# Scores of the second attention: one band of 32 rows per head, row maxima over two PSUM banks or one

### What does this kernel compute?

```python
p = jnp.einsum('bsd,ed->bse', x, Wv) + bv
p = p.reshape(b, s, h, dk).transpose(0, 2, 1, 3)
q = k = v = p
scores = jnp.einsum('bhqd,bhkd->bhqk', q, k) / math.sqrt(dk)
attn = jax.nn.softmax(scores, axis=-1)
out = jnp.einsum('bhqk,bhkd->bhqd', attn, v)
```

### What does the change do?

L is no longer one zero-padded copy per head. L and R have 32 rows per head: 24 of factors, and rows 24 to 31 which in L are ones and in R take the two rows of maxima. A score matmul reads the 26 rows of its head alone, a maxima matmul 24. The slots alternate: a "two" slot makes two blocks (two heads, next to each other in the order) into both banks of PC and reduces both with one VectorE instruction over 128x2x512; a "one" slot makes one block into bank 6. A group has 22 "two", 20 "one" and 2 turn slots, which take bank 6. A slot waits for the reduction two slots back, not three. The rows of L and R are laid out in DRAM (lsc, rsc) by DRAM-to-DRAM transfers in the preparation, and each group loads each of them with one transfer. The ones are written into both for all heads first. The zeroing of L by GpSimd is gone.

```diff
-    MAXIMA = 2 * 4 * HG * (N // TB)
-    CARRY = 16
-    SLOTS, T1, T0 = MAXIMA + 2, CARRY + 3, CARRY + 36
-    PRO, PRO_T0 = MAXIMA - CARRY + 1, 38
+    UNITS = 4 * HG * (N // TB)
+    CYCLE = 22
+    TURN_AT = 1
+    CARRY = 8
+    SLOTS = 2 * CYCLE
+    PRO = 2 * CYCLE - CARRY - 1
-    MR = 3 * HG * DK
+    MR = 3 * DK
...
-        L = [sb("attn1b", f"L{i}", [P, HG, N], R32) for i in range(2)]
+        L = [sb("attn1b", f"L{i}", [P, N], R32) for i in range(2)]
...
+            for scratch in (lsc, rsc):
+                sp.dma_start(scratch[:, MR:32, :], ONE[0:NG * HG, :].unsqueeze(1).to_broadcast([NG * HG, 32 - MR, N])
+                             ).then_inc(sem["ones"], 16)
             def load_lr(g, par):
...
+                for dst, scratch in ((L, lsc), (R, rsc)):
+                    sp.dma_start(dst[par][:].bitcast(F32), scratch[bass.ds(g * HG, HG), :, :].rearrange("h r n -> (h r) n")
+                                 ).then_inc(sem["lr"], 16)
...
             def store_halves(b):
...
+                sp.wait_ge(sem["ph_w"], b * 32 + 48)
+                for scratch, thirds in ((lsc, (phd, phd, pld)), (rsc, (phd, pld, phd))):
+                    for r, third in enumerate(thirds):
+                        sp.dma_start(scratch[bass.ds(b * (P // DK), P // DK), DK * r:DK * r + DK, :],
+                                     third[bass.ds(b * P, P), :].rearrange("(h d) n -> h d n", d=DK)).then_inc(sem["lr_w"], 16)
...
             pool.wait_ge(sem["d_x"], nth_free(0, NT - 1))
-            for t, v in ((L[0], 0.0), (L[1], 0.0), (ONE, 1.0)):
-                pool.memset(t[:].bitcast(F32), v).then_inc(sem["l_zero"], 1)
+            pool.memset(ONE[:], 1.0).then_inc(sem["l_zero"], 1)
...
             def slot(x, idx, g, par):
...
-                    nc.vector.tensor_reduce(MX[gp][:, half, j, c4, h:h + 1], mb, AX.X, ALU.max).then_inc(sem["red"], 1)
...
+                if kind == "two":
+                    nc.vector.tensor_reduce(MX[gp][:, half, u:u + 2], PC[:].rearrange("p (b k) -> p b k", k=TB),
+                                            AX.X, ALU.max).then_inc(sem["red"], 1)
                 else:
+                    nc.vector.tensor_reduce(MX[gp][:, half, u:u + 1], bank(6), AX.X, ALU.max).then_inc(sem["red"], 1)
...
             def scores(g, k, par, pair):
...
                 for jj in range(2):
-                    last = mm((PA, PB)[pair][:, TB * jj:TB * jj + TB], L[par][0:MR + 2 * HG, 2 * pair + jj, P * kc:P * kc + P],
-                              R[par][0:MR + 2 * HG, TB * half:TB * half + TB], start=True, stop=True)
+                    r = slice(32 * (2 * pair + jj), 32 * (2 * pair + jj) + MR + 2)
+                    last = mm((PA, PB)[pair][:, TB * jj:TB * jj + TB], L[par][r, P * kc:P * kc + P],
+                              R[par][r, TB * half:TB * half + TB], start=True, stop=True)
...
             def pslot(x, idx, g, par):
...
-                    pe.wait_ge(sem["red"], nth_free(x, -3))
-                if kind == "max":
...
-                    c, j, h = u // 8, (u % 8) // 2, u % 2
-                    mm(mb, L[gp][0:MR, j, P * c:P * c + P], R[gp][0:MR, TB * h:TB * h + TB],
-                       start=True, stop=True).then_inc(sem["mx"], 1)
...
+                    pe.wait_ge(sem["red"], nth_free(x, -2))
...
+                for v in range(2 if kind == "two" else 1):
+                    c4, h, j = unit_of(u + v)
+                    r = slice(32 * j, 32 * j + MR)
+                    c = 4 * half + c4
+                    last = mm(bank(4 + v if kind == "two" else 6), L[gp][r, P * c:P * c + P],
+                              R[gp][r, TB * h:TB * h + TB], start=True, stop=True)
+                last.then_inc(sem["mx"], 1)
...
-                    cuts = [mine[0:1], mine[1:2], mine[2:-1], mine[max(2, len(mine) - 1):]]
+                    cuts = [mine[0:1], mine[1:2], mine[2:3], mine[3:]]
```

More of the change, by code:

```diff
@@ L64, in build_program @@
     WCH = 4
-    MAXIMA = 2 * 4 * HG * (N // TB)
-    CARRY = 16
-    SLOTS, T1, T0 = MAXIMA + 2, CARRY + 3, CARRY + 36
-    PRO, PRO_T0 = MAXIMA - CARRY + 1, 38
+    UNITS = 4 * HG * (N // TB)
[4 more added lines that the diff above has]
+    PRO = 2 * CYCLE - CARRY - 1
     SLOTS_END = CARRY + 1
+    T1, T0, PRO_T0 = CARRY + TURN_AT, CARRY + CYCLE + TURN_AT, CYCLE - 1 + TURN_AT
     OD_W = ("od_half0", "od_half1")
-    MR = 3 * HG * DK
+    MR = 3 * DK
     AV0 = 17
@@ L84, in build_program @@
         z_std z xt xf xth xtl zt zf zth ztl aff sig bi cs cst cwt qp qs qa qb qr v1p v2p vb1 vb2 v1
-        v2 g0p g1p g0 g1 lkt lk kvp kv st tb att ot0 ot1 og0 og1 yp y y_var y_std yn yw yb xr wu_h
+        v2 g0p g1p g0 g1 lkt lk kvp kv st tb att ot0 ot1 og0 og1 yp y y_var y_std yn yw yb xr lr_w ones wu_h
         wu_l wd_h wd_l up bc silu hf hi lo down yt ytp d_x e_var e_std exn ext exf exth extl lg
@@ L231, in build_program @@
         OSB = [sb("attn1", f"OSB{i}", [P, TB]) for i in range(2)]
-        MX = [sb("attn1", f"MX{i}", [P, 2, HG, 4, 2]) for i in range(2)]
+        MX = [sb("attn1", f"MX{i}", [P, 2, UNITS]) for i in range(2)]
         MN = [sb("attn1", f"MN{i}", [P, 2, HG * 4]) for i in range(2)]
@@ L235, in build_program @@
         ML = [sb("attn1", f"ML{i}", [HG * 4, P], R32) for i in range(2)]
-        ONE = nc.alloc_sbuf_tensor_at("ONE", [P, N], R32, offset=base + 54 * KB + 32 * KB)
+        ONE = sb("attn1b", "ONE", [P, N])
         F1 = E1 * 2 * P
@@ L266, in build_program @@
         pld = nc.dram_tensor("pld", [NG * 32, N], F32)
+        lsc = nc.dram_tensor("lsc", [NG * HG, 32, N], F32)
+        rsc = nc.dram_tensor("rsc", [NG * HG, 32, N], F32)
         od = nc.dram_tensor("od", [NG * HG, 32, N], F32)
@@ L290, in wd_units, with first_unit, unit_of @@
             return slice(PAIRS // WCH * c, PAIRS // WCH * (c + 1))
+        def first_unit(pos):
+            return 0 if pos == 0 else 3 * (pos // 2) + (-1 if pos % 2 == 0 else 1)
+        def unit_of(u):
+            return u // (HG * (N // TB)), u // HG % (N // TB), u % HG
         def seq_of(at):
@@ L296, in seq_of @@
             if kind == "pro":
[L297 to L308, removed]
+                cycle = idx + (idx >= TURN_AT)
+                half, pos, ahead = cycle // CYCLE, cycle % CYCLE, 0
+            elif idx < CARRY:
+                half, pos, ahead = 1, CYCLE - CARRY + idx, 0
+            elif kind == "end":
+                return "turn", 1, 0, 0
+            else:
+                half, pos, ahead = (idx - CARRY) // CYCLE, (idx - CARRY) % CYCLE, 1
+            if pos == TURN_AT:
+                return ("turn", 1, 0, ahead - 1) if half == 0 else ("turn", 0, 0, ahead)
+            return ("two" if pos % 2 == 0 else "one"), half, first_unit(pos), ahead
         def nth(n=0, c=0):
@@ L369, in _ @@
             sp.dma_start(B2R[:], a["b2"]).then_inc(sem["w2_in"], 16)
[L370 to L375, removed]
+            sp.wait_ge(sem["l_zero"], nth(0, 0))
+            for scratch in (lsc, rsc):
+                sp.dma_start(scratch[:, MR:32, :], ONE[0:NG * HG, :].unsqueeze(1).to_broadcast([NG * HG, 32 - MR, N])
+                             ).then_inc(sem["ones"], 16)
             def load_lr(g, par):
[L378 to L383, removed]
+                for dst, scratch in ((L, lsc), (R, rsc)):
+                    sp.dma_start(dst[par][:].bitcast(F32), scratch[bass.ds(g * HG, HG), :, :].rearrange("h r n -> (h r) n")
+                                 ).then_inc(sem["lr"], 16)
             def store_halves(b):
@@ L389, in store_halves @@
                 sp.dma_start(pld[bass.ds(b * P, P), :], PL[:].bitcast(F32)).then_inc(sem["ph_w"], 16)
+                sp.wait_ge(sem["ph_w"], b * 32 + 48)
[3 more added lines that the diff above has]
+                                     third[bass.ds(b * P, P), :].rearrange("(h d) n -> h d n", d=DK)).then_inc(sem["lr_w"], 16)
             store_halves(0)
-            sp.wait_ge(sem["ph_w"], 32 + 16)
+            sp.wait_ge(sem["ones"], 32)
+            sp.wait_ge(sem["lr_w"], 96)
             load_lr(0, 0)
@@ L395, in _ @@
                 store_halves(i + 1)
-            sp.wait_ge(sem["ph_w"], 32 * B + 16)
+            sp.wait_ge(sem["lr_w"], 96 * B)
             sp.wait_ge(sem["gs"], nth(0, B - 1))
@@ L405, in maxima @@
                 sp.wait_ge(sem["m_w"], e * 32 + 96)
-                sp.dma_start(R[par][MR:MR + 2 * HG, TB * half:TB * half + TB].bitcast(F32),
-                             md[half][par].rearrange("x j q -> (x j) q")).then_inc(sem["m_r"], 16)
+                for x in range(2):
+                    sp.dma_start(R[par][MR + x:P:32, TB * half:TB * half + TB].bitcast(F32),
+                                 md[half][par, x]).then_inc(sem["m_r"], 16)
             def store_out(g, half):
@@ L509, in _ @@
                 pool.memset(t[:], 1.0).then_inc(sem["l_zero"], 1)
-            pool.wait_ge(sem["l_zero"], nth(0, 4))
+            pool.wait_ge(sem["l_zero"], nth(0, 2))
             def value_columns(g, par):
@@ L836, in slot @@
```

(59 more changed lines are left out.)

### What does the profiler show before the change?

One profiled execution on the slowest core, in us unless ns is written; L12 is line 12 of the kernel. 1 busy time (PEld: TensorE's weight loads), 2 busy tenths in 40 slices (PEclk: granted clock), 3 DMA queues, 4 the chain that ended last, 5 costly groups with the idle time before them and its releaser, 6 DMA issues.

```text
span 1880.8 us, 29767 instructions
## 1 busy us (share of the span) xinstructions
PE 1754.2 (93%) x8296; PEld 1148.5 (61%) x8296; DVE 1510.5 (80%) x2853; ACT 1077.8 (57%) x1458; POOL 110.0 (6%) x68
## 2 busy tenths in 40 slices
PE   5677699999999956999999999999999999999999
PEld 3555478888888845455555555555555546777776
DVE  6787788888888876888888888888888847888887
ACT  2323367777776743266666666666666675545554
POOL 0221200000000032300000000000000000000000
PEclk8877899999999976699999999999999999999999
DMA  6000000000000031000000000000100001001000
GB/s 184 3 0 3 3 4 1 0 0 0 0 0 0 0 109 68 18 30 30 29 29 28 23 24 20 29 29 29 29 29 29 30 13 25 21 22 26 22 18 17
DMA packets 48169, 45.98 MB, mean 24 GB/s; under 512 B 26656, under 2 KB 37232, under 8 KB 47744
## 3 DMA queue, kind: packets, MB, share of 16 engines
q1 hardware_dynamic: 48128, 45.49, 8.1%
HBM read 29.40 MB, written 15.47 MB: 24 GB/s over the span
## 4 chain that ended last, share of the span: by engine, by line
PE 58%; DVE 1%; DMA 0%; ACT 0%; issue 0%; DVEq 0%; SPq 0%; ACTq 0%
PE PD L1289 14%; PE PC L1303 11%; PE PA L1276 7%; PE PB L1276 6%; PE PD L1303 4%; PE PC L320 2%; PE PC L322 2%; PE PC L321 2%; PE PB L320 2%; PE PA L320 2%; PE PA L322 2%; PE PB L321 1%; PE PB L322 1%; PE PA L321 1%; DVE MX L844 1%; PE PD L1380 1%
## 5 line engine op out<-in xcount | busy, mean ns | idle before, releaser
L844 DVE TENSOR_REDUCE MX<-PC 128x1 f32<-128x512 f32 x704 | 459.5, 683 | 104.3 <-PE PC L1303 104.3
L1033 ACT ACTIVATE EX<-PA 128x1024 f32<-128x1024 f32 x256 | 262.4, 1025 | 284.3 <-PE PA L1276 255.9
L1303 PE MATMUL PC<-R,L 96*128 96x512 f32 x704 | 296.8, 447 | 2.2 <-ACT GTT L1025 2.0
L1289 PE MATMUL PD<-EX,VA 128*32 128x512 f32 x2048 | 273.6, 606 | 0.6 <-ACT EX L1033 0.6
L1033 ACT ACTIVATE EX<-PB 128x1024 f32<-128x1024 f32 x256 | 260.5, 1018 | 0.2 <-PE PB L1276 0.2
L1303 PEld LDWEIGHTS PC<-R,L 96*128 96x128 f32 x704 | 128.6, 193 | 181.5 <-DVE MX L844 162.8
L844 DVE TENSOR_REDUCE MX<-PD 128x1 f32<-128x512 f32 x320 | 217.9, 681 | 19.0 <-PE PD L1303 19.0
L726 DVE TENSOR_TENSOR HL<-HF,HH 128x512 fp32r<-128x512 f32 (+1 forms) x264 | 180.6, 685 | 1.0 <-ACT HH L983 0.2
L1073 ACT ACTIVATE S<-PA,COL 128x512 f32<-128x512 f32 x128 | 88.2, 689 | 148.3 <-PE PA L322 148.1
L983 ACT ACTIVATE HH<-HF 128x512 fp32r<-128x512 f32 (+1 forms) x264 | 164.3, 623 | 8.1 <-DVE HF L746 8.1
L1276 PE MATMUL PA<-R,L 104*128 104x512 f32 x512 | 163.7, 401 | 0.0
(11 more groups left out here) (258 smaller groups left out, 2892.0 us busy)
## 6 DMA issues: line engine op xcount, KB each, us to landing
od<-OSB SPq DMA_DIRECT2D x32, 256.0 KB, 2.0
R<-phd SPq DMA_DIRECT2D x32, 128.0 KB
L<-phd SPq DMA_DIRECT2D x128, 32.0 KB
WUL_RAW<-in_w_up SPq DMA_DIRECT2D x1, 2080.0 KB, 10.5
X<-in_x SPq DMA_DIRECT2D x4, 512.0 KB, 7.1
W1R<-in_w SPq DMA_DIRECT2D x2, 1024.0 KB, 6.7
phd<-PH SPq DMA_DIRECT2D x4, 512.0 KB, 2.7
pld<-PL SPq DMA_DIRECT2D x4, 512.0 KB, 3.5
```

The source lines that it names most:

```text
L844: nc.vector.tensor_reduce(MX[gp][:, half, j, c4, h:h + 1], mb, AX.X, ALU.max).then_inc(sem["red"], 1)
L1033: fn(EX1[(2 * k + pair) % 4][:], (PA, PB)[pair][:], ACT.Exp, scale=SCALE).then_inc(sem["exq"], 1)
L1289: last = mm(bank(7)[32 * j:32 * j + 32, :], VA[par][:, kc, j, :], EX1[(2 * k + j // 2) % 4][:, TB * (j % 2):TB * (j % 2) + TB], start=(kc ...
L1303: mm(mb, L[gp][0:MR, j, P * c:P * c + P], R[gp][0:MR, TB * h:TB * h + TB], start=True, stop=True).then_inc(sem["mx"], 1)
```

### What were the times without the change?

| | before |
|---|---|
| time, median of 3 runs | 1882.69 us (1880.67 to 1883.31) |
| span of the profiled execution | 1880.8 us |
| TensorE busy | 1754.2 us, 93% |
| VectorE busy | 1510.5 us, 80% |
| ScalarE busy | 1077.8 us, 57% |
| row-maxima reductions (L844), all | 704 + 320, 459.5 + 217.9 us busy |
| exponentials (L1033), all | 256 + 256, 262.4 + 260.5 us busy |
| score matmuls (L1276), all | 512 + 512, 163.7 + 162.3 us busy |

### Faster or slower?

Slower: a run takes 1.9% more time than it did.

| | before | after |
|---|---|---|
| time, median of 4 runs | 1882.1 us | 1916.8 us (1913.8 to 1926.7) |
| ratio, 95% interval | | 1.0193 (1.0168 to 1.0219): slower, by about 2% |
| span of the profiled execution | 1880.8 us | 1914.8 us |
| granted TensorE clock, mean of the span | 0.954 | 0.864 |
| granted clock, 780 to 1600 us | 1.00 | 0.79 |

The forecast was 1798 us, range 1762 to 1850. The time moved the other way.

What follows compares the result with a forecast made beforehand. The prediction took the attention to be bound by TensorE's order of work, with VectorE setting the pace after the change. It summed 1882.7 − 89 (steps) + 4 (preparation) = 1798 us, range 1762 to 1850.

Steps and rivals of the forecast that it cites:

- The attention is bound by TensorE's order of work, 3.07 us a step: Attention before the change: products 1.06 us plus serial score and maxima matmuls 1.9 us fill TensorE's 3.07 us step.
- Two matmuls in different row bands run side by side: Score and maxima matmuls: overlap saves about 0.46 and 0.3 us a step, so TensorE needs 2.2 to 2.3 us.
- VectorE then sets the pace, 2.6 us and 0.1 of waits, 2.7 instead of 3.07: Attention step after the change: VectorE's reductions and turns take 41.6 us a group, 2.6 a step, plus 0.1 waiting.
- −89 us over 240 steps: Attention steps that carry maxima: 2.7 instead of 3.07 us each, a total saving of 89 us.
- The preparation costs 0 to 10 us: Preparation before the attention: some 16 MB more through DRAM, part showing as waits, +0 to 10 us.
- The last group: End of the attention: has few slots and stays with ScalarE; no size was given.
- The strongest way to slower: Attention: row bands don't overlap, two-deep buffers add 0.25 us per step, 60 us: about 1943 us; chance of slower 0.11.

### Why was the prediction wrong?

**The main cause.** The changed kernel is slower because TensorE's granted clock falls to 1.2 GHz for a good part of the attention: mean 0.79 between 780 and 1600 us, against 1.00 before. Where the clock was full (1.00) a step took 2.73 us, where it was half (0.50) 4.09 us, and before the change, at the full clock, 3.07 us. Over the 232 steps that carry maxima from the first copy of an output half (815.4 us) to the thirtieth (1556.5 us) the mean clock was 0.78, which between the two levels is the half clock for about 0.44 of the time. Mixed in these shares of time that is 1 / (0.56/2.73 + 0.44/4.09) = 3.20 us a step; measured are (1556.5 − 815.4) / 232 = 3.19 us. The forecast had no term for the clock.

**What the fall of the clock goes with** is that score and maxima matmuls read 24 or 26 rows, where they read 96 or 104. With the old kernel's matmuls cut to 32 rows in one band (only the high halves' product, no maxima subtracted), the same slots and waits, no row bands side by side and TensorE busy 200 of 200 us, the clock was 0.50 throughout and the time 2519.5 us. With the old kernel's 96 and 104 rows and waits added until TensorE idled 31 of 200 us, the clock was 1.00. With the row bands put alone into the old slots the clock was 0.50 throughout, TensorE busy 200 of 200 us, and the time 2150.8 us. So neither idle time nor overlapping row bands is needed for the half clock, though I had first thought of idle time. Fillers of 24 rows, put into the changed kernel's idle time, left the clock at 0.50 (2226.1 us). With more work of the products' shape, in all 128 rows, added to the changed kernel, the clock rose to 0.94 to 0.96 while TensorE idled more, 34 of 200 us where it had been 18.

The Trainium skill, "TensorE: Matmul & The Clock Gate", section "What's actually happening", says that the throttled state is the default and activity lifts it, with 1.2 and 2.4 GHz as its two states; this trace agrees on the levels. By its table in "Why this matters for your kernels" a loss of clock comes from gaps in TensorE's work. No gap explains the kernel cut to 32 rows: TensorE was busy 200 of 200 us in it, as in the kernel before, and it stayed at 0.50. The advice in the same table, to slice matmuls with few rows into row bands, does not speak of the clock; here, with the bands alone, the clock was 0.50.

**Step by step:**

- "The attention is bound by TensorE's order of work, 3.07 us a step": right. TensorE waited for nothing between 1000 and 1400 us, and waits added to it, at an unchanged clock of 1.00, made the step 3.97 us.
- "Two matmuls in different row bands run side by side": right, and four do; they start within 0.02 us of each other.
- "VectorE then sets the pace, 2.6 us and 0.1 of waits, 2.7 instead of 3.07": right where the clock was full, 2.73 us, with VectorE waiting 2.7 us of 70 for the two-bank blocks and 2.6 for the single ones, 0.2 us a step. The reduction over two banks took 1.221 us, forecast 1.2, against 1.29 for two single ones.
- "−89 us over 240 steps": this is the step that failed. It holds only at the full clock, where the measured steps give (3.07 − 2.73) x 240 = 82 us, an estimate. I took the clock of before (1.00 in the row I had read) as given and put its change at nothing without a reason. With the clock as it was, the 232 steps above took 3.19 us each and not 3.07, 30 us more than before; at the full clock they would have taken (3.19 − 2.73) x 232 = 107 us less than they did, an estimate.
- "The preparation costs 0 to 10 us": 0.7 us up to the first maxima. From there to the first scores another 6 us were lost, at a clock of 0.50 in both kernels, to the larger number of maxima slots that come first; the sum had no term for them. The last group, left out of the forecast, became 4.4 us shorter (39.8 to 35.4 us).
- The strongest way to slower, that the bands would not overlap and two-deep buffers add waits (1943 us): the first half did not occur. The second is real where matmuls are serial: with the slots put alone into the old kernel it took 1939.1 us at a clock of 1.00, 57 us over the old one. It is not what slowed the whole change, for at the full clock the changed kernel was ahead by 0.34 us a step.

The two halves of the change each lose alone (269 and 57 us) and together lose 35 us. The bands alone run at the half clock all the time, 4.09 us a step. With the two-bank slots added the step at the half clock is 4.09 us as well, so the slots gain nothing there; the difference is that the clock comes up for more than half of the time, to 2.73 us a step.

**What stays open.** Fillers of 128 rows undivided, one in front of each of two slots a step, did not bring the clock back (0.50, 2529.3 us), while fillers shaped like the products did. The two kinds differ in shape, type (fp32r and fp32), length and place, and which of these counts was not separated. Nor was it whether few rows as such matter, or the array's division into 32-row bands: the kernels at the half clock throughout have both. Many rows and a busy TensorE are not enough either: in the kernel before, between 750 and 770 us, where 96-row maxima matmuls alone follow one another some 0.6 us apart, the clock was 0.50:

```profile
750.00:760.00 10.00, 10.00 (x18) 4.88 (x17) 10.00 (x17) 0.00 (x0) 10.00 (x4) 0.50 0.00 0
```

Nor is it shown what let the clock rise at some moments in the changed kernel and never in the one with bands alone. Before one of its falls TensorE had waited 0.93 us; in the changed kernel single waits reached 1.1 us, with 96 rows only waits of up to 0.8 us were tried. So idle time may still play a part in when the clock falls once few rows are read.

### What carries over to other kernels?

Before cutting the rows that a matmul reads, ask what keeps TensorE's clock up, and read the granted clock in fine stretches of the trace after: a mean of 0.8 can be 2.4 and 1.2 GHz in turns. Zero-padded rows that look like waste may be what holds the clock; here the attention ran at 1.00 with matmuls of 96 and 104 rows and at 0.50 with the same matmuls cut to 32. A gain in step time must be priced at both levels: here 2.73 us at the full and 4.09 us at the half clock, with 3.07 us to beat.

### What I had not expected of the hardware

- The clock stayed at 0.50 with TensorE busy 200 of 200 us: in the old kernel cut to 32 rows, from 750 us to the end of the attention. In the old kernel itself it came up between 780 and 800 us.
- It stayed at 1.00 with TensorE idle for 31 of 200 us, in a kernel whose score and maxima matmuls read 104 and 96 rows.
- A filler matmul of 128 rows between banded ones took 0.72 us to the start of the next matmul at the half clock, where serial 32-row matmuls of the same 512 columns started 0.43 us apart (1103.37 to 1103.80).
- Matmuls in four row bands started at 1390.40, 1390.41, 1390.42 and 1390.42 us. "TensorE: Matmul & The Clock Gate" of the Trainium skill, section "The mechanism", says that matmuls on different row groups overlap; the trace agrees.
